# A graph network with a Mamba layer on one core: feeds split between VectorE and GpSimd, B/C rows loaded three states ahead, two of eight columns weighed by ScalarE

**Profiler page.** How to read it: one execution, slowest core, us unless ns; L and a number is a source line. 1 busy time by engine, 2 the same in 40 slices (tenths; PEclk the granted TensorE clock), 3 DMA queues, 4 the chain that set the end, 5 groups by cost and what they waited for, 6 DMA issues and landing times. The chain is left out here.

```text
span 3204.6 us, 26496 instructions
## 1 busy us (share of the span) xinstructions
PE 1677.7 (52%) x5719; PEld 932.9 (29%) x5719; DVE 1927.3 (60%) x3855; ACT 1373.5 (43%) x4398; POOL 1338.2 (42%) x1280
## 2 busy tenths in 40 slices
PE   4200000024967167525555555554039649999998
PEld 3200000013746123201111111122025425555556
DVE  6978777767735158667888877876553361111111
ACT  2069888831211146545555555463135322222223
POOL 1767777730001667667777777763110000000000
PEclk9555555566968578755665656656569869999999
DMA  3257766630002556565555555554330200000000
GB/s 114 75 170 237 243 216 217 216 102 8 0 14 98 161 187 200 182 229 174 176 192 183 179 186 177 169 148 139 106 118 0 80 4 7 0 7 7 7 7 8
DMA packets 175985, 379.89 MB, mean 119 GB/s; under 512 B 36102, under 2 KB 94117, under 8 KB 162406
## 3 DMA queue, kind: packets, MB, share of 16 engines
q1 hardware_dynamic: 129446, 252.51, 22.9%
q0 software_dynamic: 46400, 125.94, 13.9%
HBM read 224.11 MB, written 154.24 MB: 118 GB/s over the span
## 5 line engine op out<-in xcount | busy, mean ns | idle before, releaser
L1188 PE MATMUL later_bank<-later_arena,ident 128*128 128x512 f32 (+1 forms) x448 | 368.4, 924 | 336.3 <-DVE later_arena L1375 334.7
L551 POOL DMA_INDIRECT later_got<-table_d,src_idx x416 | 461.6, 1110 | 116.0 <-issue 85.9
L551 POOL DMA_INDIRECT first_got<-table_d,src_idx x416 | 404.8, 973 | 191.5 <-issue 123.5
L572 ACT ACTIVATE first_bank<-first_got,first_weight 128x65 f32<-128x65 f32 x1648 | 401.7, 299 | 64.4 <-DVE first_run L649 64.2
L572 ACT ACTIVATE later_bank<-later_got,later_weight 128x65 f32<-128x65 f32 x1360 | 341.9, 300 | 44.0 <-DVE later_run L649 44.0
L1298 POOL TENSOR_TENSOR later_arena<-later_U,later_rows 128x512 f32<-128x512 f32 (+1 forms) x224 | 271.9, 1216 | 185.2 <-DMA later_rows<-bc_d 123.8
L2311 DVE SCALAR_TENSOR_TENSOR X<-experts_y_ps,experts_share,X 128x256 f32 (+1 forms) x200 | 83.5, 477 | 393.1 <-PE experts_y_ps L2223 393.1
L2184 POOL COPY experts_xt<-HLT 128x512 f32 (+2 forms) x14 | 7.5, 571 | 736.5 <-DVEq L2317 463.3
L2260 ACT ACTIVATE experts_h<-experts_p,experts_shift,experts_scale 128x512 f32<-128x512 f32 (+1 forms) x224 | 151.8, 728 | 355.2 <-PE experts_p L2206 234.5
L1259 ACT ACTIVATE later_bank<-later_DT,later_a 128x512 f32<-128x512 f32 (+1 forms) x224 | 143.8, 642 | 346.1 <-DVE later_arena L1365 343.4
L1188 PEld LDWEIGHTS later_bank<-later_arena,ident 128*128 128x128 f32 x448 | 105.9, 287 | 579.5 <-DVE later_arena L1375 569.0
(11 more groups left out here) (428 smaller groups left out, 3279.5 us busy)
## 6 DMA issues: line engine op xcount, KB each, us to landing
sums_d<-first_run SPq DMA_DIRECT2D x52, 1056.0 KB, 4.6
sums_d<-later_run SPq DMA_DIRECT2D x52, 1056.0 KB, 5.0
later_rows<-bc_d SPq DMA_DIRECT2D x192, 256.0 KB, 7.0
first_got<-table_d,src_idx POOLq DMA_INDIRECT x416, 3.0
later_got<-table_d,src_idx POOLq DMA_INDIRECT x416, 3.1
expert_w<-in_L_ffn_W SPq DMA_DIRECT2D x2, 2048.0 KB
table_d<-first_out_rows SPq DMA_DIRECT2D x25, 132.0 KB, 1.7
table_d<-begin_out_rows SPq DMA_DIRECT2D x25, 132.0 KB, 1.9
```

The lines of the kernel that those rows point to most:

```text
L551: pool.indirect_dma_start(self.got[:, slot, u, :], None, self.D["table"], bass.IndirectOffsetOnAxis(self.C["src_idx"][:, col:col + 1], 0)) ...
L572: ins = act.activation(self.lanes[n % self.LANES][:, cells], self.got[:, g % self.RING, u, cells], ACT.Copy, scale=self.weight[:, g % 2, h ...
L1188: pe.matmul(self.y_ps[m][:, 0:W], C["ident"][:], self.seen[:, i % self.DEEP, 0:W], start=False, stop=s == STATES - 1).then_inc(self.sums, 1)
```

**Starting point.**

| kernel before | |
|---|---|
| median of 3 runs | 3208.81 us (3208.11 to 3211.09) |
| profiled execution: time, span | 3206.37 us, 3204.6 us |
| VectorE busy, whole span | 1927.3 us (60%) |
| ScalarE busy | 1373.5 us (43%) |
| GpSimd busy | 1338.2 us (42%) |
| joint block, both halves | about 1095 to 2200 us |

**Reference program.**

```python
# graph attention: a softmax over the edges that end in a node, then a weighted sum of source rows
e = leaky_relu(s_src[src] + s_tgt[tgt], 0.2)
attn = exp(e - max) / (segment_sum(exp(e - max), tgt) + 1e-16)
agg = segment_sum(proj[src] * attn[:, :, None], tgt, num_segments=n)
...
# Mamba over the nodes in order of degree: 256 channels, 16 states
dA = jnp.exp(dt[:, :, None] * A)
dBx = (dt * xc)[:, :, None] * Bm[:, None, :]
def step(h, t):
    dA_t, dBx_t, C_t = t
    h = dA_t * h + dBx_t
    return (h, h @ C_t)
```

**Modification.** Of a unit's feeds those of half m = 0 stay on GpSimd and those of m = 1 are made by VectorE, two units ahead of the one whose product with C comes next; the semaphore of the feeds becomes one for each half. In the loop SyncE loads the rows of state n + 3 during unit (n, 1), where it loaded those of n + 1 during unit (n, 0). In the first 18 groups of the joint block ScalarE weighs two of eight columns where it weighed four, and VectorE weighs six where it weighed four. In the first layer the ring of gathered groups goes from seven to six, so that five groups are gathered ahead of the placing of the scores where it was six; the slots of normalised rows go from four to eight, and those of the one-hot rows from five to eight.

```diff
@@ -273,7 +273,7 @@
         self.C, self.D, self.X, self.XN, self.W, self.a_src, self.a_dst, self.esd, self.loaded = C, D, X, XN, W, a_src, a_dst, esd, loaded
         self.raw, self.mv = st.sb("n_raw", [P, TILES, 6]), st.sb("n_mv", [P, TILES, 2])
         self.rstd, self.std = st.sb("n_rstd", [P, TILES]), st.sb("n_std", [P, TILES])
-        self.slots = TILES if XN is not None else 4
+        self.slots = TILES if XN is not None else 8
         self.rows = XN if XN is not None else st.sb("n_rows", [P, self.slots, DIM])
         self.xt = st.sb("xt", [P, self.XTS, KT, 2 * P])
         self.w_raw, self.w = st.sb("w_raw", [P, KT, DIM]), st.sb("w", [P, KT, DIM + 2 * HEADS])
@@ -413,7 +413,7 @@
 class Counts:
 
 
-    HOTS = 5
+    HOTS = 8
 
     def __init__(self, st, C, name, hist, iota, loaded, hot=None):
         self.C, self.hist, self.iota, self.loaded, self.name, self.st = C, hist, iota, loaded, name, st
@@ -699,7 +699,7 @@
 def first_layer_stage(nc, st, C, D, G, X):
 
 
-    AHEAD = 7
+    AHEAD = 6
     banks = [st.ps(f"bank{i}", [P, 512]) for i in range(6)]
     small = st.ps("small", [P, 512])
     iota_ps = st.ps("iota_ps", [P, 512])
@@ -985,6 +985,7 @@
 
 
     SLOTS, DEEP = 4, 4
+    POOL_FEEDS = (0,)
     SMALL = 1.0 / 64
     STEPS = 8 * (SPANS + 1)
 
@@ -1015,10 +1016,11 @@
         self.xc_kept, self.gate_kept, self.dt_kept, self.u_kept, self.bc_kept, self.span_in, self.y_kept = (
             [sem(f"{n}{s}") for s in range(2)] for n in ("xc_kept", "gate_kept", "dt_kept", "u_kept", "bc_kept", "span_in", "y_kept"))
         names = ("w_loads", "folded", "hist", "turned", "zt", "xm", "xs", "zm", "zs", "bm", "bs", "sm", "ss", "asked", "answered", "series", "soft", "done",
-                 "ready", "decays", "feeds", "scans", "seens", "sums", "ends", "cleared", "omade", "oout")
+                 "ready", "decays", "scans", "seens", "sums", "ends", "cleared", "omade", "oout")
         (self.w_loads, self.folded, self.hist, self.turned, self.zt, self.xm, self.xs, self.zm, self.zs, self.bm, self.bs, self.sm, self.ss, self.asked,
-         self.answered, self.series, self.soft, self.done, self.ready, self.decays, self.feeds, self.scans, self.seens, self.sums, self.ends, self.cleared,
+         self.answered, self.series, self.soft, self.done, self.ready, self.decays, self.scans, self.seens, self.sums, self.ends, self.cleared,
          self.omade, self.oout) = (sem(n) for n in names)
+        self.feeds = [sem(f"feeds{m}") for m in range(KT)]
         self.units = [(c, s, m) for c in range(SPANS) for s in range(STATES) for m in range(KT)]
         self.otiles = [t for c in range(SPANS) for t in range(4 * c, 4 * c + self.tiles(c))]
 
@@ -1038,7 +1040,8 @@
         c, s = divmod(n, STATES)
         at = slice(c * SPAN, c * SPAN + self.cols(c))
         if n >= self.SLOTS:
-            sp.wait_ge(self.feeds, (n - self.SLOTS + 1) * KT)
+            for m in range(KT):
+                sp.wait_ge(self.feeds[m], n - self.SLOTS + 1)
         sp.dma_start(self.rows[:, n % self.SLOTS, 0, 0:self.cols(c)], self.D["bc"][s, at].partition_broadcast(P)).then_inc(self.b_in[n % self.SLOTS], 16)
         if n >= self.SLOTS:
             sp.wait_ge(self.seens, (n - self.SLOTS + 1) * KT)
@@ -1102,8 +1105,8 @@
         self.load_span(sp, 1)
         outs = 0
         for i, (c, s, m) in enumerate(self.units):
-            if m == 0 and self.SLOTS - 1 <= i // KT < SPANS * STATES - 1:
-                self.load_bc(sp, i // KT + 1)
+            if m == 1 and i // KT + 3 >= self.SLOTS and i // KT + 3 < SPANS * STATES:
+                self.load_bc(sp, i // KT + 3)
             if c and c + 1 < SPANS and s == 1 and m == 1:
                 sp.wait_ge(self.cleared, KT * c)
                 self.load_span(sp, c + 1)
@@ -1291,11 +1294,11 @@
             W, n = self.cols(c), i // KT
             if s == 0 and m == 0:
                 self.span_loaded(pool, c)
-            if m == 0:
+            if m in self.POOL_FEEDS:
                 pool.wait_ge(self.b_in[n % self.SLOTS], 16 * (n // self.SLOTS + 1))
-            if i >= self.DEEP:
-                pool.wait_ge(self.scans, i - self.DEEP + 1)
-            pool.tensor_tensor(self.feed[:, i % self.DEEP, 0:W], self.U[:, self.slot(c), m, 0:W], self.rows[:, n % self.SLOTS, 0, 0:W], ALU.mult).then_inc(self.feeds, 1)
+                if i >= self.DEEP:
+                    pool.wait_ge(self.scans, i - self.DEEP + 1)
+                pool.tensor_tensor(self.feed[:, i % self.DEEP, 0:W], self.U[:, self.slot(c), m, 0:W], self.rows[:, n % self.SLOTS, 0, 0:W], ALU.mult).then_inc(self.feeds[m], 1)
             yield
 
     def prepare(self, v):
@@ -1357,12 +1360,24 @@
             c, s, m = self.units[i]
             W = self.cols(c)
             v.wait_ge(self.decays, i + 1)
-            v.wait_ge(self.feeds, i + 1)
+            v.wait_ge(self.feeds[m], i // KT + 1)
             if i >= self.DEEP:
                 v.wait_ge(self.seens, i - self.DEEP + 1)
                 v.wait_ge(self.ends, min((i - self.DEEP) // KT + 1, last_end))
             start = self.end[:, m, s:s + 1] if c else 0.0
             v.tensor_tensor_scan(self.state[:, i % self.DEEP, 0:W], self.decay[m][:, 0:W], self.feed[:, i % self.DEEP, 0:W], start, ALU.mult, ALU.add).then_inc(self.scans, 1)
+
+        def fill(i):
+            c, s, m = self.units[i]
+            W, n = self.cols(c), i // KT
+            if m in self.POOL_FEEDS:
+                return
+            if s == 0:
+                self.span_loaded(v, c)
+            v.wait_ge(self.b_in[n % self.SLOTS], 16 * (n // self.SLOTS + 1))
+            if i >= self.DEEP:
+                v.wait_ge(self.scans, i - self.DEEP + 1)
+            v.tensor_tensor(self.feed[:, i % self.DEEP, 0:W], self.U[:, self.slot(c), m, 0:W], self.rows[:, n % self.SLOTS, 0, 0:W], ALU.mult).then_inc(self.feeds[m], 1)
 
         def see(i):
             c, s, m = self.units[i]
@@ -1382,8 +1397,12 @@
             self.span_loaded(v, c)
             for m in range(KT):
                 v.tensor_tensor(self.Y[:, m, 0:W], self.GATE[:, self.slot(c), m, 0:W], self.y_ps[m][:, 0:W], ALU.mult).then_inc(self.cleared, 1)
+        fill(0)
+        fill(1)
         scan(0)
         for i, (c, s, m) in enumerate(self.units):
+            if i + 2 < len(self.units):
+                fill(i + 2)
             if i + 1 < len(self.units):
                 scan(i + 1)
             if c and s == 0 and m == 0:
@@ -1398,7 +1417,7 @@
 
     RING, FIRST = 4, 18
     banks = [st.ps(f"bank{i}", [P, 512]) for i in range(8)]
-    shares = [GROUP // 2 if g < FIRST or g == GROUPS - 1 else GROUP for g in range(GROUPS)]
+    shares = [2 if g < FIRST else GROUP // 2 if g == GROUPS - 1 else GROUP for g in range(GROUPS)]
     summed = Sum(st, C, D, ed, banks[0:3], RING, shares)
     mamba = Mamba(st, C, D, G, banks[4:8] + banks[3:4])
 
```

**Estimate beforehand.** VectorE was taken as the busiest engine in both halves of the joint block. Second half -74 us, first half -10 us and first layer -4 us sum to -88 us, giving 3120 us, between 3080 and 3165.

**Outcome.** The kernel now needs 4.2% less time.

The changed kernel takes 3074.55 us (median of 4 runs, 3073.66 to 3076.15) against 3209.95 us before in the same comparison: a ratio of 0.9576, 95% interval 0.9559 to 0.9593, 135 us less.

A forecast was written before the change was run, and what follows sets the result against it.

The forecast's parts named there:

- The main cause: Second half: B rows loaded one state ahead hold GpSimd 110.8 us before feeds, so its gathers come late.
- The rival that the forecast named: Second half: late gathers not owed to B rows, 124 us stay, ending near 3255 us; no separate chance given.
- The waits: Second half: loading three states ahead takes 110 us off VectorE's 124.0 us wait for gathered rows, leaving some 14.
- The first half: Joint block's first half: ScalarE weighs 36 columns fewer, VectorE's own product grows by 13 us; -10 us net.
- the first layer: First layer: a ring of six, more slots and earlier placing give -4 us; its gathers fill GpSimd throughout.
- VectorE's own account in the second half: Second half: VectorE gains +81 us for 112 products and gets back 45 us of stretch.
- The products: Second half: 112 products on VectorE at 666 ns undisturbed cost +75 us, plus about 6 us for issue.
- The stretch: Second half: feeds on GpSimd cost L1375 alone 51 us; half the feeds give back 45 us over all VectorE lines.
- the forecast's reading that short operations stretch whenever a feed runs: Second half, VectorE: short operations lengthen beside any GpSimd feed; L1375 averages 933 ns against 666 undisturbed.

**Why the direction was right and the size was not.**

A feed is the product U\*B with which a unit of the Mamba block starts; VectorE then makes the unit's scan and its product with C, and between the units it adds up the gathered rows of the edges. The second half is the part of the joint block in which these units run.

**The main cause held.** The kernel gained 135 us mainly because B rows loaded three states ahead hardly hold GpSimd's queue any more, in which gathers stand behind feeds. With the loads alone put back to one state ahead the kernel took 3154.5 us, 80 us more than the changed kernel's 3074.6. GpSimd then waited 214.7 us for B rows and VectorE 82.0 us for gathered rows; in the changed kernel it is 25.2 and 18.2 us. With the split of the feeds alone undone it took 3120.8 us, 46 us more. These two and the 13 us won ahead of the units add up to 139 us, close to the 135 measured. The rival that the forecast named, late gathers that are not owed to the B rows (its terms add up to some 3258 us, where the forecast wrote 3255), did not come. That GpSimd had been loaded too heavily is ruled out as the cause of the late gathers: with all feeds back on it and the rows early, the wait for gathered rows was 27.9 us, not 124.0.

**The waits were sized well.** The forecast took 110 us off VectorE's wait for gathered rows in the second half; that wait fell by 105.8 us, from 124.0 to 18.2, and all of its idle time by 114.0 us. The first half was to give 10 us and gave 8.7, the first layer 4 and 4.5; these two are read from where the time went, for no run undoes these parts alone.

**The step that failed was VectorE's own account in the second half**: +81 us for 112 products, -45 us for operations that no longer stretch (take longer beside a feed on GpSimd than undisturbed), so +36 us busy. Measured: -6.5 us. This difference of 42 us is nearly all of the 47 by which the forecast missed the gain. It has two parts.

*The products cost less.* The forecast took 112 x (0.666 + 0.05) us. In the trace of the changed kernel the next instruction starts 0.60 us after such a product on average, before its recorded end (it starts at 1753.77 us, is recorded with 0.68 us, and the next starts at 1754.37), and 16 of the 112 are 128 columns wide, with 0.22 us to the next start. That makes about 61 us. The run with the other 112 feeds moved to VectorE as well agrees: busy time rose by 13.8 us while 46 us of stretch went, which leaves about 60 us for 112 products. Issue cost must not be added to a recorded duration here; the overlap has to be taken off.

*The stretch was larger, and more of it went.* With all feeds on VectorE nothing is left to collide with, and the lines of its trace give the undisturbed time: 663 ns for the product with C and 682 ns for VectorE's own feed, and 46.9 us in all for six lines of the edge sums, L601 to L624 (without the tiny copy L602). Against these, the excess of VectorE's 512-column products and feeds and of those six lines is:

| kernel | feeds on GpSimd | stretch on VectorE | per feed |
|---|---|---|---|
| before | 224 | 111 us | 0.50 us |
| changed | 112 | 46 us | 0.41 us |
| changed, rows one state ahead | 112 | 54 us | 0.48 us |
| changed, all feeds on GpSimd | 224 | 143 us | 0.64 us |
| changed, feed released by the product with C | 112 | 65 us | 0.58 us |

The kernel before had lost 111 us so, where the forecast read 51 us off one line and allowed some 90 for all; the six lines had lost 59 us, as much again as the product with C. One of them, L606, with 0.22 us undisturbed, in the kernel before:

```profile
L606 DVE TENSOR_TENSOR_SCAN later_ahead<-cuts,later_score 128x36 f32<-128x36 f32 x32 | 25.3, 791 | 0.0
```

Halving the feeds gives back 56 us of the 111, and the lower price per feed another 9. With 61 for the products, -65 for the stretch and -114 for the waits the second half comes to -118 us; measured were -120.5. Of the 46 us left, 44 lie on the six lines.

**Why the price per feed fell.** An operation with both inputs in SBUF that finds a feed under way on the other engine ends only after it. In the kernel before this struck the product with C:

```profile
1833.81 1.27 POOL L1298 TENSOR_TENSOR later_arena<-later_U,later_rows 128x512 f32<-128x512 f32 x1
1834.23 1.41 DVE L1375 TENSOR_TENSOR later_arena<-later_arena,later_rows 128x512 f32<-128x512 f32 x1
```

The feed ends at 1835.08 us and the product 0.56 us later, somewhat less than the 0.66 us that it takes undisturbed. In the second half 37 of 224 feeds of the kernel before were released by a scan; the others started behind a B row or behind other work of GpSimd, wherever VectorE was just then. After the change 85 of 112 are released by a scan, the instant at which VectorE goes on to the product with C. In 84 of these the product is first and keeps its undisturbed time, so the forecast's reading that short operations stretch whenever a feed runs does not hold here; a 512-column feed then takes 1.62 us on average, and much of it runs beside additions and scans that read PSUM. These do not stretch: the scan takes 1.27 us with or without a feed beside it. That the moment matters was tested: with the feed released by the product with C instead of the scan, VectorE's own feeds took 1304 ns where they took 696, and the kernel took 3153.3 us, 79 us more than the changed kernel; about 60 of these were not stretch but gathers that came late again. The early rows bring most of the fall: with as many feeds but the rows one state ahead, 20 of 112 were released by a scan, and the price was 0.48 us.

One kind of case costs more than a whole feed. When GpSimd goes from a gather straight into a feed, the feed can pass an operation of VectorE that is recorded as begun during the gather. In the kernel before the product with C then took up to 2.39 us:

```profile
1500.28 0.95 POOL L551 DMA_INDIRECT later_got<-table_d,src_idx  x1 [0.30 <-issue]
1500.69 2.39 DVE L1375 TENSOR_TENSOR later_arena<-later_arena,later_rows 128x512 f32<-128x512 f32 x1
...
1501.25 1.27 POOL L1298 TENSOR_TENSOR later_arena<-later_U,later_rows 128x512 f32<-128x512 f32 x1
```

By a count over the timelines, operations that are recorded as begun before the feed lost 38 of the 111 us in the kernel before and 4 of the 46 us after the change; no run tests why the feed wins there.

The Trainium skill's page "SBUF — State Buffer", section "SBUF: two separate sides", calls the port pair of the two engines "an exclusive lock, not a bandwidth split", taken by whichever starts first, and counts VectorE operations with two SBUF inputs among those that need it against a GpSimd operation that reads SBUF. The traces agree on what is excluded: operations with both inputs in SBUF stretched, and but for 0.8 of the 111 us in the kernel before only where a feed ran beside them; those with one input in PSUM kept 0.47 and 1.27 us. On who is first they agree where a wait ended just before the feed, but not by the recorded starts where the feed followed straight on a gather. The Trainium skill's page "Perfetto Trace Analysis", section "Optimizing Scalar/DVE Operations", says that moving work between these two engines might not help; here the split was worth 46 us against all feeds on GpSimd, and nothing clear against all on VectorE (3069.6 us, 0.9548 of the kernel before, 0.9528 to 0.9567, against 0.9559 to 0.9593).

What stays open is how much of the 46 us that the split is worth is owed to the number of feeds and how much to their moments: with all feeds on GpSimd both change, 0.64 us for each of 224 against 0.41 for each of 112. There 98 of 224 feeds were released by a scan, a larger share than in the kernel before, and yet the price was higher, so this share alone does not set the price; operations begun before a feed lost 47 of the 143 us.

**What to carry to other kernels.**

Where one engine issues gathers and also computes, in one order, whatever its computing waits for delays the gathers (80 us here): look for the input that comes late and load it as far ahead as the consumer can run, before work is moved off the engine. Price an operation that moves to a busy engine by the distance between starts in the trace (here 0.60 us where 0.68 are recorded), and an operation that leaves a neighbour by what all lines of the other engine lose to it, not by the largest line alone. Which operation stretched here, and by how much, depended on when the feed started: 46 us in all when a scan released it, 65 when the product with C did. So look at what releases the operation.

**What was not expected of the hardware.**

An operation on VectorE of 0.2 us can take about 1 us on average: L604 works on 128x32 elements in 183 ns without feeds on GpSimd and took 980 ns on average with all 224 there. And an engine's long wait need not be slack: GpSimd stood 139.7 us before scans in the changed kernel, and with its feeds released one product of 0.66 us later VectorE waited 60 us more for gathered rows.
